# Macaron block: loops over batches and key heads written out, next batch's first layer norm moved into the last feed-forward group

### What is the reference?

```python
# x: (2, 2048, 256); 16 query heads, 4 key heads of 64; hidden size 768; weights of ffn are integers / 127
x = x + 0.5 * ffn(layernorm(x))
x = x + attention(layernorm(x))      # rotary embedding, causal softmax, output projection
x = x + 0.5 * ffn(layernorm(x))

def ffn(x):
    return (silu(x @ wg.T) * (x @ wu.T)) @ wd.T
def attention(x):                    # q, k, v = x @ Wq, x @ Wk, x @ Wv; each key head serves 4 query heads
    scores = where(causal, rope(q) @ rope(k).T * 64**-0.5, -1e30)
    return (softmax(scores) @ v) @ Wo
```

### What does the change do?

The loops over batches and over key heads become Python loops, so their bodies are written out and every count in the attention is a constant; the loops over feed-forward groups stay hardware loops. The first layer norm of batch 1 (statistics, rsqrt, apply, transposes, split) is issued inside the last feed-forward group of batch 0, in the way of every other group; only batch 0 has one of its own in front.

```diff
--- before.py
+++ after.py
@@ -86,27 +86,16 @@
 
 
 
-    def __init__(self, engine, per_pass):
-        self.engine = engine
+    def __init__(self, per_pass):
         self.per_pass = per_pass
-        self.before = {k: engine.alloc_register(f"before_{k}") for k in per_pass}
-        self.scaled = engine.alloc_register("scaled")
-        self.value = [engine.alloc_register(f"count_{i}") for i in range(4)]
-        self.n = 0
+        self.before = {}
 
     def start(self, passes, counted=None):
 
-        for k, n in self.per_pass.items():
-            self.engine.reg_mul(self.scaled, passes, n)
-            self.engine.reg_add(self.before[k], self.scaled, LEAD + (counted[k] if counted else 0))
+        self.before = {k: passes * n + LEAD + (counted[k] if counted else 0) for k, n in self.per_pass.items()}
 
     def __call__(self, kind, offset):
-        if offset == 0:
-            return self.before[kind]
-        self.n += 1
-        register = self.value[self.n % len(self.value)]
-        self.engine.reg_add(register, self.before[kind], offset)
-        return register
+        return self.before[kind] + offset
 
 
 class AttentionPlan:
@@ -504,7 +493,7 @@
                     if m == (3 if this is not None else 0) and following is not None:
                         rsqrt(following)
 
-            count = Counts(pool, {k: per_pass[k] for k in ("tile2", "tile3", "block", "acc", "ring")})
+            count = Counts({k: per_pass[k] for k in ("tile2", "tile3", "block", "acc", "ring")})
 
             def attention(plan, b, kv, early=None):
 
@@ -546,20 +535,21 @@
                     elif s == ("LN", 1):
                         rsqrt(b * LN_PER_BATCH + 2 * GROUPS)
 
-            with pool.Fori(0, B) as b:
+            for b in range(B):
                 ln, f = b * LN_PER_BATCH, b * 2 * GROUPS
-                rsqrt(ln)
+                if b == 0:
+                    rsqrt(ln)
                 ffn(f, None, ln + 1)
                 with pool.Fori(1, GROUPS - 1) as g:
                     ffn(f + g, ln + g * 2, ln + g * 2 + 1)
                 ffn(f + GROUPS - 1, ln + 2 * GROUPS - 2, None)
                 attention(plan_first, b, 0)
-                with pool.Fori(0, KV - 1) as kv:
+                for kv in range(KV - 1):
                     attention(plan_body, b, kv)
                 attention(plan_last, b, KV - 1)
                 with pool.Fori(0, GROUPS - 1) as g:
                     ffn(f + GROUPS + g, None, ln + 2 * GROUPS + 1 + g)
-                ffn(f + 2 * GROUPS - 1)
+                ffn(f + 2 * GROUPS - 1, None, ln + LN_PER_BATCH if b < B - 1 else None)
 
 
         @block.scalar
@@ -603,7 +593,7 @@
                         act.wait_ge(h_done, f * HC + m + LEAD)
                         nc.scalar.copy(h_hi[:, m - 1, :], h32[:, (m - 1) % 2, :]).then_inc(h_hi_ready, 1)
 
-            count = Counts(act, per_pass)
+            count = Counts(per_pass)
 
             def attention(plan, b, kv):
 
@@ -656,9 +646,10 @@
                             act.wait_ge(ring_ready, count("ring", plan.ready_no["SUM", 0]))
                         nc.scalar.activation(probsT[:, i % P_SLOTS, :], ring_bank[plan.bank(s)][:, :], ACT.Exp).then_inc(exp_done, 1)
 
-            with act.Fori(0, B) as b:
+            for b in range(B):
                 ln, f = b * LN_PER_BATCH, b * 2 * GROUPS
-                keep_hi(ln)
+                if b == 0:
+                    keep_hi(ln)
                 ffn(f)
                 keep_hi(ln + 1)
                 with act.Fori(1, GROUPS - 1) as g:
@@ -668,7 +659,7 @@
                 ffn(f + GROUPS - 1)
                 keep_lnT(ln + 2 * GROUPS - 2, GROUPS - 2)
                 attention(plan_first, b, 0)
-                with act.Fori(0, KV - 1) as kv:
+                for kv in range(KV - 1):
                     attention(plan_body, b, kv)
                 attention(plan_last, b, KV - 1)
                 keep_hi(ln + 2 * GROUPS)
@@ -676,6 +667,8 @@
                     ffn(f + GROUPS + g)
                     keep_hi(ln + 2 * GROUPS + 1 + g)
                 ffn(f + 2 * GROUPS - 1)
+                if b < B - 1:
+                    keep_hi(ln + LN_PER_BATCH)
 
 
         @block.vector
@@ -716,7 +709,7 @@
                     nc.vector.tensor_tensor(xT_lo[:, c, :], turn_bank[c][:, :], xT_hi[:, c, :].bitcast(F32),
                                             ALU.subtract).then_inc(lo_ready, 1)
 
-            def ffn(f, g, this=None, following=None, loaded=None, meanwhile=None):
+            def ffn(f, g, this=None, following=None, loaded=None, meanwhile=None, then=None):
 
 
                 for m in range(HC):
@@ -738,11 +731,11 @@
                         if step == 0:
                             if loaded is not None:
                                 dve.wait_ge(x_loaded, loaded)
-                            ln_stats(following, g + 1)
+                            ln_stats(following, g + 1 if then is None else then)
                         elif step == 1:
                             ln_var(following)
                         elif step == 2:
-                            ln_apply(following, g + 1, xn_first, following - 1 if this is not None else following)
+                            ln_apply(following, g + 1 if then is None else then, xn_first, following - 1 if this is not None else following)
                 if following is not None:
                     keep_lo(f + 1)
                 if meanwhile is not None:
@@ -753,7 +746,7 @@
                     nc.vector.scalar_tensor_tensor(tiles, ffn_bank[a][:, :], 0.5 * DEQUANT, tiles,
                                                    ALU.mult, ALU.add).then_inc(ffn_added, 1)
 
-            count = Counts(dve, per_pass)
+            count = Counts(per_pass)
 
             def attention(plan, b, kv, early=None):
 
@@ -841,20 +834,21 @@
                         nc.vector.tensor_tensor(tile, ring_bank[plan.bank(s)][:, 0:D], tile,
                                                 ALU.add).then_inc(ring_emptied["dve"], 1)
 
-            with dve.Fori(0, B) as b:
+            for b in range(B):
                 ln, f, loads = b * LN_PER_BATCH, b * 2 * GROUPS, b * GROUPS * 16
-                dve.wait_ge(x_loaded, loads + 16)
-                ln_stats(ln, 0)
-                ln_var(ln)
-                ln_apply(ln, 0, xn_first, ln)
-                keep_lo(f)
+                if b == 0:
+                    dve.wait_ge(x_loaded, 16)
+                    ln_stats(ln, 0)
+                    ln_var(ln)
+                    ln_apply(ln, 0, xn_first, ln)
+                    keep_lo(f)
                 ffn(f, 0, None, ln + 1, loads + 32)
                 with dve.Fori(1, GROUPS - 1) as g:
                     ffn(f + g, g, ln + g * 2, ln + g * 2 + 1, (b * GROUPS + g) * 16 + 32)
                 ffn(f + GROUPS - 1, GROUPS - 1, ln + 2 * GROUPS - 2, meanwhile=lambda: attention(plan_first, b, 0, early=True))
                 attention(plan_first, b, 0, early=False)
 
-                with dve.Fori(0, KV - 1) as kv:
+                for kv in range(KV - 1):
                     attention(plan_body, b, kv)
                 attention(plan_last, b, KV - 1)
                 keep_lo(f + GROUPS)
@@ -862,7 +856,10 @@
                 dve.sem_inc(ln_step)
                 with dve.Fori(0, GROUPS - 1) as g:
                     ffn(f + GROUPS + g, g, None, ln + 2 * GROUPS + 1 + g)
-                ffn(f + 2 * GROUPS - 1, GROUPS - 1)
+                if b < B - 1:
+                    ffn(f + 2 * GROUPS - 1, GROUPS - 1, None, ln + LN_PER_BATCH, loads + GROUPS * 16 + 16, then=0)
+                else:
+                    ffn(f + 2 * GROUPS - 1, GROUPS - 1)
 
 
         @block.tensor
@@ -934,7 +931,7 @@
                     if half == 0 and following is not None and this is not None:
                         turn_xn(following, xn_first, kept)
 
-            count = Counts(pe, per_pass)
+            count = Counts(per_pass)
 
             def attention(plan, b, kv, early=None):
 
@@ -1047,9 +1044,10 @@
                                                     start=(pair == 0), stop=(pair == PAIRS - 1))
                         last.then_inc(ring_ready, 1)
 
-            with pe.Fori(0, B) as b:
+            for b in range(B):
                 ln, f = b * LN_PER_BATCH, b * 2 * GROUPS
-                turn_xn(ln, xn_first)
+                if b == 0:
+                    turn_xn(ln, xn_first)
                 ffn(f, None, ln + 1)
                 with pe.Fori(1, GROUPS - 1) as g:
                     ffn(f + g, ln + g * 2, ln + g * 2 + 1, b * GROUPS + g)
@@ -1058,7 +1056,7 @@
                 attention(plan_first, b, 0, early=False)
                 pe.wait_ge(lnT_kept, (b + 1) * GROUPS * DC + LEAD)
                 pe.sem_inc(pe_step)
-                with pe.Fori(0, KV - 1) as kv:
+                for kv in range(KV - 1):
                     attention(plan_body, b, kv)
                 attention(plan_last, b, KV - 1)
                 for engine in ("act", "dve", "exp"):
```

### Where does the old version spend its time?

How to read it: one execution, slowest core, us unless ns; L and a number is a source line. 1 busy time by engine, 2 the same in 40 slices (tenths; PEclk the granted TensorE clock), 3 DMA queues, 4 the chain that set the end, 5 groups by cost and what they waited for, 6 DMA issues and landing times.

```text
span 2467.2 us, 50252 instructions
## 1 busy us (share of the span) xinstructions
PE 2351.6 (95%) x12988; PEld 1689.9 (68%) x13092; DVE 1468.1 (60%) x3418; ACT 1050.6 (43%) x2131; POOL 1707.7 (69%) x1619
## 2 busy tenths in 40 slices
PE   7899999999999999998988999999999999999988
PEld 6667666776677667766866676667766776677667
DVE  5676556665576557654565765476656665576544
ACT  4344444444444444443434444434443444444434
POOL 5456985788568877686435578956985788668854
PEclk9989999999999999999999999999999999999999
DMA  4000000000000000000100000000000000000001
GB/s 133 0 1 1 1 1 3 1 1 2 2 1 2 1 1 2 1 1 1 52 19 1 1 1 1 1 3 1 1 1 2 2 1 1 2 1 1 1 1 34
DMA packets 11670, 17.86 MB, mean 7 GB/s; under 512 B 496, under 2 KB 10224, under 8 KB 11376
## 3 DMA queue, kind: packets, MB, share of 16 engines
q1 hardware_dynamic: 8448, 8.39, 1.1%
q0 software_dynamic: 1088, 3.67, 0.6%
q10 hardware_dynamic: 1840, 2.36, 0.3%
HBM read 10.22 MB, written 4.19 MB: 6 GB/s over the span
## 4 chain that ended last, share of the span: by engine, by line
PE 79%; issue 12%; POOL 6%; DVE 2%; POOLq 0%; DVEq 0%; ACT 0%; ACTq 0%
PE bank L1010 20%; PE bank L1025 20%; PE bank L1008 11%; PE bank L998 11%; PE bank L973 6%; PE bank L1045 4%; POOL split L500 4%; PE bank L984 3%; PE bank L1037 2%; PE bank L911 0%; PE bank L929 0%; POOL rstd L494 0%; DVE bank L804 0%; POOL rotated L519 0%; POOL stage L526 0%
## 5 line engine op out<-in xcount | busy, mean ns | idle before, releaser
L543 POOL TENSOR_TENSOR work<-work 128x512 f32<-128x512 f32 x960 | 1272.6, 1327 | 390.7 <-PE bank L1037 337.9
L657 ACT ACTIVATE work<-bank 128x512 f32<-128x512 f32 x1088 | 646.1, 599 | 655.3 <-PE bank L1010 384.2
L1010 PE MATMUL bank<-split 128*128 128x512 f32 x2176 | 681.7, 394 | 0.0
L801 DVE TENSOR_REDUCE chunk_max<-bank 128x1 f32<-128x512 f32 (+1 forms) x768 | 474.6, 641 | 255.5 <-PE bank L998 253.4
L1025 PE MATMUL bank<-work,values 128*64 128x256 f32 x4352 | 529.7, 385 | 2.9 <-issue 2.6
L1008 PE MATMUL bank<-diag,ones_r 128*128 128x512 f32 x1088 | 478.1, 439 | 23.5 <-issue 13.7
L1010 PEld LDWEIGHTS bank<-split 128*128 128x128 f32 x2176 | 410.9, 189 | 80.7
L1025 PEld LDWEIGHTS bank<-work,values 128*64 128x64 f32 x4352 | 287.7, 136 | 204.1 <-issue 57.5
L998 PE MATMUL bank<-split 128*128 128x512 f32 (+2 forms) x1280 | 423.3, 400 | 3.5 <-DVE chunk_max L804 3.5
L804 DVE CUSTOM_DVE_ANT_0 bank<-bank,causal 128x384 f32<-128x384 f32 (+3 forms) x512 | 284.6, 563 | 136.4 <-PE bank L998 131.8
L998 PEld LDWEIGHTS bank<-split 128*128 128x128 f32 x1280 | 237.6, 191 | 78.9 <-issue 31.8
(11 more groups left out here) (77 smaller groups left out, 2147.0 us busy)
## 6 DMA issues: line engine op xcount, KB each, us to landing
res<-in_L_attn_hidden_states SPq DMA_DIRECT2D x8, 512.0 KB, 3.6
out<-res SPq DMA_DIRECT2D x8, 512.0 KB, 2.9
wqkv<-in_L_attn_Wq POOLq DMA_DIRECT2D x2, 512.0 KB, 8.8
wout<-in_L_attn_Wo POOLq DMA_DIRECT2D x4, 256.0 KB, 11.1
work<-in_L_ffn_w_gate ACTq DMA_DIRECT2D x1, 768.0 KB, 5.0
work<-in_L_ffn_w_up ACTq DMA_DIRECT2D x1, 768.0 KB, 8.0
work<-in_L_ffn_w_down ACTq DMA_DIRECT2D x1, 768.0 KB, 12.0
cos_t<-rope_cos POOLq DMA_DIRECT2D x1, 512.0 KB, 13.9
```

Of the source, the lines that this page charges most:

```text
L543: nc.gpsimd.tensor_tensor(row_acc[:, u % 2, :], probsT[:, i % P_SLOTS, :], other, ALU.add).then_inc(added, 1)
L657: nc.scalar.activation(probsT[:, i % P_SLOTS, :], ring_bank[plan.bank(s)][:, :], ACT.Exp).then_inc(exp_done, 1)
L801: nc.vector.tensor_reduce(cell, src, AX_X, ALU.max).then_inc(ring_emptied["dve"], 1)
L1010: last = nc.tensor.matmul(sb_, keys[:, part, j * P:(j + 1) * P], queries[:, :, u * P:(u + 1) * P], start=False, stop=(part == 1 and j < u))
```

### What were the times without the change?

| | |
|---|---|
| time, median of 3 | 2471.02 us (2470.78 to 2471.19) |
| profiled execution | 2469.24 us, span 2467.2 us |
| mean granted TensorE clock | 0.981 of full speed |
| TensorE matmul busy | 2351.6 us (95%), 12988 instructions |
| VectorE, ScalarE, GpSimd busy | 60%, 43%, 69% |
| instructions in the span | 50252 |
| chain of waits | PE 79%, issue 12%, POOL 6%, DVE 2% |
| instruction queues (q8, q14) | 2.06 and 1.38 MB |

### Faster or slower?

The kernel now needs 1.7% less time.

| | before | after |
|---|---|---|
| time, median | 2471.02 us | 2429.45 us (2428.65 to 2430.78) |
| ratio, 95% interval | | 0.9834 (0.982 to 0.9847) |
| profiled execution, span | 2467.2 us | 2426.8 us |
| mean granted TensorE clock | 0.981 | 0.989 |
| instructions in the span | 50252 | 38788 |

The account below looks back on a forecast made before the run. TensorE was taken to bound the kernel (busy 95%, 79% of the chain of waits). Back edges 24 us plus turn 11.5 us made 35.5 us saved, less 1.5 us given back: 2437 us, range 2425 to 2450.

Parts of the forecast that it names:

- Four stalls of TensorE and the slow clock behind them: At the key-head loop's four back edges: 13.7 us idle plus 4 x 2.5 us of slow clock go, 24 us saved.
- VectorE, ScalarE and GpSimd have slack: Across the kernel, these three engines were taken to have time to spare; the sum has no term for them.
- The turn between the batches, 11.5 us: From batch 0's last down matmul to batch 1's first gate matmul: about 9.5 us saved, plus about 2 us behind it.
- Its 2 us for slow matmuls behind the turn: Behind the turn from batch 0 to batch 1: about 2 us of slow matmuls saved, four having taken 2.07 us.
- No gain for the register sums: Register sums dropping out of the attention were counted as nothing: 122 ns per matmul with sums, 128 ns mostly without.
- 1.5 us given back for waits that the stalls covered: Taken off the 35.5 us of savings, for waits that the removed stalls had hidden; no single place named.
- Fresh code might stall TensorE, the way to 2572 us: Written-out code, fetched fresh: five 3.4 us stalls in each of eight passes add 136 us; chance of slower 0.04.

### Why was the prediction right in its main part, and where it missed?

The forecast was 2437 us; the kernel took 2429.45 us, ratio 0.9834 (0.982 to 0.9847), 41.6 us less than before.

**The main cause is the long jump back of the hardware loop over key heads, on TensorE first and VectorE second.** In the kernel before, TensorE's branch takes 3.28 to 3.89 us each time it jumps back over a whole attention pass, and 0.22 to 0.25 us when it jumps back over one feed-forward group. With this loop alone written out, on TensorE alone, the kernel took 2453.07 us (17.4 us less), on TensorE and VectorE 2444.54 us (26.2 less), on TensorE, ScalarE and GpSimd 2454.72 us, and on all but TensorE 2469.46 us (ratio 0.9999, 0.999 to 1.0008). During each long jump of TensorE one packet of 16 KB of instructions is moved, which takes 0.98 to 1.51 us; no short jump of the kernel before has one. The Trainium skill ("Runtime: NRT & Kernel Launch", Instruction fetch mechanics) says that a taken branch to a target outside the engine's instruction window has to fetch the target page first, an instruction-fetch stall. By that rule, the trace agrees: long jumps are dear on every engine (2.4 us and more) and near ones are not, and on TensorE only the long ones come with a packet. That packet lasts three to four tenths of the jump; what the rest is spent on stays open. The Trainium skill ("Advanced Engine Details and Errata", Control Flow Timing) gives about 108 ns for a compare and branch. The measurement decides: 0.08 us where the loop is left, 0.22 to 0.25 us for a near jump and 3.28 to 3.89 us for a far one, all on TensorE.

**Four stalls of TensorE and the slow clock behind them, 24 us: right in sum.** The idle time was read as 13.7 us, and the clock as 2.5 us for each edge, since it stood at 0.50 of full speed (1.2 GHz) for 4.2 us behind the first one and at 0.89 for 4.0 us more. The other three edges bear that out: 0.50 for 4.2 us, then 0.82 to 0.85 for about as long. The start times of the matmuls show 5.8, 6.1, 5.9 and 6.4 us, 24.2 in all. The 10.5 us beyond the idle time are about what the clock accounts for (four times 2.5): the idle time cost three quarters as much again after it had ended. With the jump gone on TensorE the same stretch runs at 1.00.

**VectorE, ScalarE and GpSimd have slack: the step that failed.** They do, by their busy share (60%, 43%, 69%), and while TensorE itself jumps their jumps cost nothing. But once TensorE goes straight on, VectorE's jump comes to light: its first masked maximum of a pass then starts 2.5 us after the scores are there, behind 2.98 us of idle time, and TensorE finds its banks full. The 26.2 us against the 17.4 us put some 9 us on it. The forecast of the whole change came out near by luck in this step, because the change wrote out all four engines' loops; for TensorE's loop alone it would have promised 24 us and got 17.4.

**The turn between the batches, 11.5 us: mechanism right, size a little low.** It gave 12.1 us. With only the layer norm put back behind the end of batch 0 the kernel took 2439.35 us, 9.9 us more than the changed one. About 2 us more were VectorE's jump back of the batch loop, in front of the layer norm's statistics: the wait of TensorE for the normalised tokens fell from 7.95 to 5.82 us with the loop written out and the layer norm still in its old place. The forecast had counted the wait, rightly, as gone, without seeing what it was made of. Its 2 us for slow matmuls behind the turn came right by luck. They were the whole duration of four matmuls (2.07 us), which take 1.09 us at full clock; but the clock stayed at 0.50 until about 1252 us, so that the matmuls of the new batch lost 1.9 us in all.

**No gain for the register sums: right.** With all counts of the attention as register sums again and both loops written out the kernel took 2429.26 us, against 2429.45 us. It had been argued from the pace of the matmuls: 122 ns each in the attention with a sum for each pair, 128 ns each in the feed-forward, mostly without.

**1.5 us given back for waits that the stalls covered: wrong in sign.** Outside the back edges and the turn nothing was given back in sum: another 4.0 us were saved, in pieces of 1.1 us at most. They are there too with the register sums kept, so they are not the sums. The two largest, late in the last attention pass of each batch, show also when the loop over key heads is written out on all engines but TensorE, where the total doesn't change. What the pieces are stays open. The forecast was 7.6 us short: 5.5 in this step, 0.6 at the turn, 0.2 at the back edges, and 1.3 between the medians (41.6 us) and the two traces (40.3 us).

**Fresh code might stall TensorE, the way to 2572 us: did not happen.** The attention passes run one behind the other without an "issue" wait in front of their first matmul. Already before, the last pass was written out behind the loop, and TensorE's branch on leaving the loop took 0.08 us.

### What carries over to other kernels?

Look up the branch of every hardware loop in the records of the sequencers: a jump back over a long body has its price on each engine for each turn of the loop (here 2.4 to 3.9 us), and on TensorE the slow clock behind it added about 2.5 us each time. Write such loops out on all engines that meet at the edge, not only on the bound one, since the second engine's jump shows when the first is gone; short bodies can stay loops. Register sums ahead of waits needed no care in this kernel.

### What did the runs show of the hardware that I had not expected?

- The price of a jump depends on how far back it goes, not on it being a jump: 0.22 to 0.25 us over a feed-forward group and 3.28 to 3.89 us over an attention pass or a batch, on TensorE.
- Over 11,000 instructions more in the span (49886 against 38788) changed the time by 0.2 us in the median, within the spread.
- Written-out code asked for no more instruction traffic. With both loops written out and the register sums kept, 49886 instructions in the span, the two instruction queues moved 3.05 MB; the kernel before moved 3.44 MB for 50252, the changed one 2.34 MB for 38788. So the traffic goes roughly with the instructions that are run, and the bodies of the loops had been brought in anew on each turn.
- One instruction packet of 16 KB on queue 8 starts 0.9 to 1.0 us into each long jump of TensorE, and none comes with a short one in the kernel before.
